# Three layers' TensorE program: the first pair and the first drain step move into the loop, with jumps

**Profile.** How to read it: one execution, slowest core, us unless ns; L and a number is a source line. 1 busy time by engine, 2 the same in 40 slices (tenths; PEclk the granted TensorE clock), 3 DMA queues, 4 the chain that set the end, 5 groups by cost and what they waited for, 6 DMA issues and landing times. The chain is left out here.

```text
span 3556.0 us, 202068 instructions
## 1 busy us (share of the span) xinstructions
PE 3114.6 (88%) x86496; PEld 2138.3 (60%) x86496; DVE 2436.3 (69%) x3756; ACT 2231.1 (63%) x3645; POOL 2121.5 (60%) x1147
## 2 busy tenths in 40 slices
PE   5877786999977999978999968999999996999998
PEld 3555565777765777766777753333333333777776
DVE  6655546888866888856888854444444444899996
ACT  3544454777755777745777745777777774556554
POOL 2223315999956999946999944444444443666664
PEclk8888887999998999987999988999999998999998
DMA  2232334555543555544555541111111111000000
GB/s 79 100 90 84 91 113 140 175 173 181 176 160 123 178 179 172 172 155 129 171 176 178 177 152 51 54 58 57 55 56 53 56 44 39 13 13 13 13 13 10
DMA packets 206411, 366.15 MB, mean 103 GB/s; under 512 B 107186, under 2 KB 124146, under 8 KB 206018
## 3 DMA queue, kind: packets, MB, share of 16 engines
q1 hardware_dynamic: 194610, 350.25, 31.1%
q10 hardware_dynamic: 7920, 10.03, 0.9%
q0 software_dynamic: 3744, 3.84, 0.8%
HBM read 206.31 MB, written 157.71 MB: 102 GB/s over the span
## 5 line engine op out<-in xcount | busy, mean ns | idle before, releaser
L1302 POOL TENSOR_TENSOR rstd<-var,mhalf 128x16 f32<-128x16 f32 x512 | 1530.1, 3003 | 743.3 <-DVE var L1079 737.8
L571 PEld LDWEIGHTS ps<-d,hp 128*32 128x32 f32 x32768 | 412.1, 113 | 272.4 <-issue 113.7
L571 PE MATMUL ps<-d,hp 128*32 128x48 f32 x32768 | 494.3, 212 | 84.5 <-issue 42.4
L1093 DVE TENSOR_TENSOR zt<-ps,rstd 128x512 f32<-128x512 f32 x512 | 351.8, 687 | 230.9 <-POOL rstd L1302 226.4
L1079 DVE TENSOR_REDUCE var<-sq 128x16 f32<-128x528 f32 x384 | 403.9, 1052 | 99.1 <-ACT sq L777 98.3
L817 ACT COPY asb<-ps 128x384 f32<-128x384 f32 x512 | 254.0, 496 | 317.7 <-PE ps L571 199.7
L777 ACT ACTIVATE sq<-ps 128x512 f32<-128x512 f32 x512 | 288.3, 597 | 170.1 <-PE ps L496 126.5
L546 PE MATMUL ps<-ident,hp 128*128 128x128 f32 x2048 | 377.9, 309 | 11.1 <-ACT ho L801 7.3
L496 PEld LDWEIGHTS ps<-cwl,hc 64*64 64x64 f32 x16384 | 272.4, 139 | 140.0 <-issue 133.8
L479 PE MATMUL ps<-zb,ex 48*128 48x512 f32 x1024 | 305.2, 672 | 42.3 <-DVE zb L1139 32.5
L507 PEld LDWEIGHTS ps<-dyi,gt 64*48 64x48 f32 x16384 | 231.9, 124 | 181.9 <-issue 170.0
(11 more groups left out here) (171 smaller groups left out, 4807.1 us busy)
## 6 DMA issues: line engine op xcount, KB each, us to landing
h_scratch<-ho SPq DMA_DIRECT2D x256, 512.0 KB
hc<-h_scratch SPq DMA_DIRECT2D x256, 512.0 KB, 4.4
wsb<-in_w SPq DMA_DIRECT2D x64, 288.0 KB
gin<-g_scratch SPq DMA_DIRECT2D x252, 72.0 KB
gin<-g_scratch SPq DMA_DIRECT2D x504, 36.0 KB
g_scratch<-hp SPq DMA_DIRECT2D x32, 192.0 KB, 4.0
g_scratch<-hp ACTq DMA_DIRECT2D x32, 192.0 KB, 4.5
tokens<-wsb SPq DMA_DIRECT2D x256, 4.0 KB
```

What stands on the lines that cost most here:

```text
L571: last = nc.tensor.matmul(a_ps[row:row + 32, 2 * TRIG * k:2 * TRIG * k + 2 * TRIG], hp[b][:, u, 8 * j + k].rearrange("p v r -> p (v r)"), ...
L1093: nc.vector.tensor_tensor(by_px(zt[h][:, u]), by_px(main_ps(s, h, u)), scale, ALU.mult).then_inc(norm_ready, 1)
L1302: nc.gpsimd.tensor_tensor(rstd[u][:], var[u][:], mhalf[:], ALU.pow).then_inc(rstd_ready, 1)
```

**Old kernel.**

| what | value |
| --- | --- |
| median of three executions | 3550.07 us (3547.88 to 3560.9) |
| the profiled execution's own time | 3557.81 us |
| its span | 3556.0 us |
| PE busy | 3114.6 us (88%) |
| DVE / ACT / POOL busy | 2436.3 / 2231.1 / 2121.5 us |
| mean granted TensorE clock | 0.936 |
| instruction fetches, queue q8 | 110 packets, 1.80 MB |

**Computes.**

```python
B, H, W = 16, 64, 64                      # the kernel takes 64 such images, 32 channels
WIDTH, LAYERS, M1, M2 = 32, 4, 12, 12
def spectral_conv(x, w1, w2):
    x_ft = jnp.fft.rfft2(x)
    out_ft = zeros(...)
    out_ft[:, :, :M1, :M2]  = einsum('bixy,ioxy->boxy', x_ft[:, :, :M1, :M2], w1)
    out_ft[:, :, -M1:, :M2] = einsum('bixy,ioxy->boxy', x_ft[:, :, -M1:, :M2], w2)
    return jnp.fft.irfft2(out_ft, s=(h, w))
h = layer_norm(x @ fc0_w + fc0_b)
for i in range(LAYERS):
    x1 = spectral_conv(h, w1[i], w2[i])
    x2 = einsum('bchw,oc->bohw', h, conv_w[i]) + conv_b[i]
    h = layer_norm(x1 + x2)               # over the channels
    if i < LAYERS - 1:
        h = gelu(h)
...                                        # heads, text tokens, attention and experts follow
```

**Patch.** The loop now runs steps 0 to 32. Each part of the body that does not apply at one of its ends is put under a condition on the loop counter; only the three calls of step 33 stay written out. Counted with the nested ones, the body has fourteen conditions in place of six. The wait on `cw_ready` stands once ahead of the layer.

```diff
 # conv
-                if isinstance(g, int) and g == 0 and h == 0:
+                if is_last(s) and isinstance(g, int) and g == 0 and h == 0:
                     pe.wait_ge(cw_ready, s)
 # layer
+                def where_here(g):
+                    return nullcontext() if isinstance(g, int) else pe.If(g < PAIRS)
+
+                def where_old(g):
+                    return nullcontext() if isinstance(g, int) else pe.If(g >= 1)
+
                 def step(g):
-                    edge = isinstance(g, int)
-                    here = not edge or g < PAIRS
-                    old, older = not edge or 1 <= g <= PAIRS, not edge or g >= 2
-                    if here:
+                    with where_here(g):
                         conv(s, 0, g, 0)
-                    if older:
+                    with where_old(g):
                         with where_older(g):
                             turn(s, 0, g - 2, 1, 1)
                             f2(s, 0, g - 2, 0)
-                    if old:
                         turn(s, 0, g - 1, 0, 0)
-                    if older:
                         with where_older(g):
                             f2(s, 0, g - 2, 1)
-                    if old:
                         turn(s, 0, g - 1, 0, 1)
 
-                    if here:
+                    with where_here(g):
                         widen(s, 0, g, 1)
-                    if old:
+                    with where_old(g):
                         f1(s, 0, g - 1, 0)
-                    if here:
+                    with where_here(g):
                         conv(s, 0, g, 1)
                     for j, piece in enumerate(((0, 6), (6, 11), (11, 16))):
-                        if here:
-                            with where_next(g):
-                                i1(s, g + 1, *piece)
-                        if old and j == 2:
-                            turn(s, 0, g - 1, 1, 0)
-                        if old:
+                        with where_next(g):
+                            i1(s, g + 1, *piece)
+                        with where_old(g):
+                            if j == 2:
+                                turn(s, 0, g - 1, 1, 0)
                             f1(s, 0, g - 1, j + 1)
-                    if not edge or g < PAIRS - 1:
-
-                        with where_next(g):
-                            widen(s, 0, g + 1, 0)
+                    with where_next(g):
+                        widen(s, 0, g + 1, 0)
+                pe.wait_ge(cw_ready, s)
                 widen(s, 0, 0, 0)
-                step(0)
-                with pe.Fori(1, PAIRS) as g:
+                with pe.Fori(0, PAIRS + 1) as g:
                     step(g)
-                step(PAIRS)
-                step(PAIRS + 1)
+                turn(s, 0, PAIRS - 1, 1, 1)
+                f2(s, 0, PAIRS - 1, 0)
+                f2(s, 0, PAIRS - 1, 1)
```

**Estimate beforehand.** The prediction took TensorE to bound the loop and summed 3550 + 9 (conditions) - 6 (fetches of the loop's body) + 3 (mix) = 3556 us. Its range was 3530 to 3600 us, eight times in ten.

**Outcome.** New time over old: 1.002, so close to no change.

| what | before | after |
| --- | --- | --- |
| median | 3551.42 us (3541.81 to 3560.9, 34 executions) | 3558.08 us (3547.67 to 3565.8, 34 executions) |
| ratio, 95% interval | | 1.002 (1.0013 to 1.0027) |
| span of the profiled execution | 3556.0 us | 3559.6 us |
| PE busy | 3114.6 us | 3126.3 us |
| instructions in the profile | 202068 | 203394 |

What follows compares the result with a forecast made beforehand.

Steps and rivals of the forecast that it cites:

- TensorE bounds the loop: In the loop where the change acts, TensorE was taken as the limit, busy 328 us of 340 us.
- open time there counts almost in full: In TensorE's loop, whatever a jump costs in open time was to lengthen the kernel almost in full.
- The price of the conditions: Eight added conditions in the loop, 0 to 0.03 us each: at most 22 us over three layers, likelier about 9 us.
- the fetches of the loop's body: At the loop's first run, step 0 takes fetch gaps earlier, partly under a VectorE wait: 2 us saved per layer, 6 us.
- The charge for the mix: In the mix behind each layer, the fetch head start from the written-out drain may shrink: 1 us per layer, 3 us.
- The strongest way to slower: In the loop, jumps unhidden where two or three meet, 0.06 us each: 45 us, 3590 us; slower by over 0.5% 0.35.
- the way to faster: In loop and mix, nearly all fetch gaps go, 5 and 3 us per layer: 3526 us; faster by over 0.5% 0.17.
- the drain would gain nothing: At the layer's end, which waits mostly for ScalarE and VectorE, the drain itself was to gain nothing.

Runs made afterwards that it cites:

- run 31: Not a follow-up run: in "run 31 times in each of three layers" it counts how often the loop of steps 1 to 31 executes; no time of its own.

**Why the prediction came out right, and which of its steps did not.**

A step here is one turn of TensorE's loop, in which the layer advances by one pair of images. The mix is the written-out product with the modes' weights behind each layer.

The main cause of the slowdown is the eight added conditions in TensorE's loop. With the conditions alone, and no step moved into the loop, the kernel took 3564.76 us, 1.0045 of before (1.0028 to 1.0061), and a step went from 14.42 to 14.58 us, 0.163 us in each of 93 steps, 15 us. The moved steps give about half of it back, longer mixes counted in, so that the change as a whole costs 7 us (3558.08 us against 3551.42 us).

The prediction said that TensorE bounds the loop and that open time there counts almost in full. The first half is right: TensorE is busy 328 of 340 us. The second is not: of 0.37 us opened at the three main places of a step, 0.19 us vanished in the wait for ScalarE before `f1`, which fell from 1.303 to 1.109 us from the start of `widen` to that of `f1`. A kernel with one condition in front of the first `turn` showed it by itself: 0.263 us opened, 0.07 us came through to the step. Where the place lies matters: with only the three conditions on the loop's upper end, 0.12 us opened between `f1` and the second `conv`, `widen` to `f1` fell by just 0.03 us, and 0.09 us came through. ScalarE's work for the next `f1` starts from that second `conv`, so an opening ahead of it delays both engines; this reason is read from the program and was not tested apart.

The price of the conditions was the mis-sized term. The prediction took 0 to 0.03 us each from an existing condition that cost nothing, and called 9 us likely and 22 us the most; it was 15 us. What failed is the reading of one place as the price of all. At most places the added conditions show little or nothing (`turn` to `widen` stayed at 0.647 us), and at three they open 0.11 to 0.14 us: between the first `conv` and `turn`, between `f1` and the second `conv`, and between the last `i1` and `turn`, each time behind a group of short matmuls. That is not the whole condition, as `f1` to the later pieces of `i1` stayed at 0.818 us with an added condition's end between them; what sets the three apart was not tested. Three conditions on the loop's upper end alone gave 0.09 us a step, the five on its lower end alone 0.07 us, and all eight 0.163 us: they add up. The Trainium skill, page "Advanced Engine Details and Errata", section "Control Flow Timing", gives 51 ns for a plain branch and 108 ns for one that compares. One of each per condition would be, as an estimate by that page, 8 x 0.159 = 1.27 us a step; the trace shows 0.163 us. If those prices hold here, most of such time lay behind queued work, and a price per branch can't be added up as the price of a step.

The prediction expected 2 us per layer from the fetches of the loop's body, 6 us in all, since step 0 in the loop would take the gaps partly under a wait for VectorE. The mechanism was right, and the size was too low: from the first `widen` to that of the fourth pair the three layers took 153.0 us, where they had taken 165.9 us; the wait for VectorE in the second layer fell from 6.55 to 2.76 us. The gaps were not fewer: over these pairs of all three layers they grew from 12.3 to 16.6 us in sum, most of it ahead of that wait. The granted clock does not explain the 12.9 us, as its mean over the three starts was 0.74 before and after, though the third layer's start before, the longest with 59.0 us, had 0.67. In the three other kernels with a written-out start the first three pairs took 157.7 to 161.3 us at a mean granted clock of 0.77 to 0.78. With the start in the loop and nothing of the drain they took 147.6 us at 0.81, and in the changed kernel with 128 further instructions ahead of the layers 146.5 us at 0.79. The changed kernel's 153.0 us are 5 to 8 us below the three written-out starts, at a lower clock, and the other two are 10 to 15 us below them. So the gain is 5 to 15 us, likelier about twice the 6 expected, and it moves by some us with the place of the code.

The charge for the mix, 3 us, had the right sign for the wrong reason. The prediction argued that the written-out drain gives the fetch of the mix a head start. The three mixes behind the layers did grow, from 56.8 to 61.8 us. But with 128 further instructions ahead of the layers, and the drain still in the loop, they took 54.8 us, in one execution. What decides is where the mix's code falls in the blocks that are fetched: a last block that begins 43 matmuls before the end of the mix brings one more stop. TensorE stood idle for 20.7 us inside the three mixes before the change, for 25.0 us after it, and for 18.9 us with the code shifted.

So the forecast of 6 us slower, with 7 measured, stands on three terms that were all too small: 15 in place of 9 us for the conditions, 13 in place of 6 us for the start, and 5 in place of 3 us for the mixes. The errors offset each other, 6 and 2 us against 7. That the range held rests on its width; that the sum came within 1 us is luck. The strongest way to slower, jumps that are not hidden where two or three meet, is the one that was half true: they do show, at three places, but half of it is absorbed. (Its sum, 3550 + 45 - 6 + 3, makes 3592 us and not 3590 us, and the 3526 us of the way to faster leave the conditions out; neither bears on the outcome.) That the drain would gain nothing was right: from `widen` of pair 31 to the mix the three layers took 92.8 us before and 94.4 us after.

**What to carry to other kernels.**

A condition in a loop that a matmul engine bounds has no price of its own: what it costs depends on what is queued ahead of it, and on whether a wait that does not itself move with the opening follows it: here 0.19 us of 0.37 us vanished in one. Put the conditions in one loop with nothing else changed and read start to start at each place. When a change makes straight code shorter or longer, everything behind it shifts among the fetched blocks; a few microseconds in a part that the change never touched can come from that, and a run with padding ahead of it tells.

**What the runs showed of the hardware.**

A loop of more than 1,160 matmuls and weight loads, run 31 times in each of three layers, was not fetched anew at each turn: at about 64 B an instruction (16 KB for each 250 or so, by the gaps in the mix; an estimate) it is some 74 KB, and 93 turns would be 6.9 MB, but the queue moved 1.80 MB in the whole kernel. A gap at the first run through a body can be long, and the changed kernel's were longer, up to 4.07 us against 2.82 us before. But the jumps over parts not needed are not shown to be the reason: with the conditions alone and the start written out one such gap took 4.78 us. And 128 semaphore increments of TensorE lengthened the way from mix to `i1` from 10.59 to 20.98 us, so that they took at most 0.16 us each (20.98 us over 128).
